# A layer of scans on one Trainium2 core: the difference that closes each scan group moved to GpSimd, and TensorE's state products of group k+2 placed ahead of its outputs of group k

## Chip, cores and metric

The kernel runs on one core of one Trainium2 chip. The metric is device time in microseconds of one execution; lower is better. The kernel before was run three times, with a median of 761.07 us (760.32 to 762.03).

## What is computed

The reference is four blocks in a row over 2 sequences of 1024 tokens with 128 features, each ending in a residual sum and a layer norm: a state-space layer, a mixture of 64 small experts, two attention blocks, and a second mixture of experts. The change touches only the state-space layer:

```python
x, z = jnp.split(jnp.einsum('bld,ed->bel', hidden_states, in_proj_w), 2, axis=1)
x = _silu(causal_conv(x, conv_w) + conv_b)
K = 2.0 * jnp.real(jnp.einsum('hn,hnl->hl', C * dB, jnp.exp(dtA[:, :, None] * ell)))
y = irfft(rfft(x) * rfft(K))[..., :L] + D_skip * x
out = jnp.einsum('bel,de->bld', y * _silu(z), out_proj_w)
```

It has 256 channels with 16 complex states each. The kernel doesn't use a transform. It cuts the 1024 positions into 32 blocks of 32 (Q = 32, NJ = 32). Inside a block the convolution with K is a product with a small Toeplitz matrix. Between blocks each complex state is carried by a recurrence over the 32 blocks.

## The kernel before

The channels are worked off in NG = 8 groups of 8 channels times 4 row quarters. For group k:

- TensorE, `to_states(k)` (lines 426 to 441): 64 products with weights EU and 64 with EV, 32x32 weights on 64 columns each, give the block sums u and v in banks 0 or 1 and 2 or 3, by the parity of k. Each is 128x512 floats. It raises uv_ready. From k = 2 on it waits until VectorE has read the pair of two groups before (uv_used).
- VectorE, `dve_ssm` (lines 672 to 716): four multiplications of u and v (each in PSUM) by the cosines and sines of the block turns (lines 698 to 701), a sum and a difference (703, 704), two scans (706, 707), two multiplications that turn the result back (708, 709), and the difference of these two (712), which writes the state hc[k % 2] and raises state_ready. A `link` after an instruction makes the engine wait for that instruction's own completion before it issues the next. After group 0 it also transposes the second half of the inputs (716).
- GpSimd, `pool_ssm` (lines 488 to 498): fills the decay factors of the scans, rho_g[k % 2], with one copy and one small memset. From k = 2 on it waits for the state of group k-2.
- TensorE, `to_outputs(k)` (lines 443 to 460): 32 products with the Toeplitz taps TP and 32 with F1 on the states hc, into bank 4 or 5. It waits for the state of group k, for the taps (a DMA, at k = 0 and 4) and, from k = 2 on, for the copy of the outputs of group k-1.
- TensorE, `gates` (line 415): for k < 6, one product of 128x512 for the gate z.
- ScalarE: copies the outputs out of PSUM (line 549, y_copied) and applies silu to the gate (536).

TensorE's instructions are in program order. Before the loop stand to_states(0), two gates, four products for the taps, and to_states(1). The loop (lines 468 to 477) then issues to_states(k+1) for k from 1 to 6, to_outputs(k), and a gate. VectorE's program order is group after group, then `turn_back(0)` (transpose, line 677), `gate(0)` (four products, 684), `turn_back(1)`, which waits for the copy of the outputs of group 7, `gate(1)`, and the sum with the residual (724). TensorE's output projection (483) and the first layer norm (lines 277 to 329) come next. SyncE waits for the outputs of group 7 before it starts two loads of weights of the mixture (lines 780, 781); the second of them releases GpSimd's splitting of weights (234, 235), which runs beside VectorE's part of the norm (311, 312, 329).

Of the kernel before, what the change touches and what calls it, by code (L numbers as in the profile page):

```python
# [11 lines left out]
B, L, DM = 2, 1024, 128  # L12
# [6 lines left out]
NJ = L // Q  # L19
GC = 8  # L20
NG = MH * 32 // GC
# [146 lines left out]
def build(nc, dram, out):  # L168
# [3 lines left out]
    ADD, SUB, MUL = ALU.add, ALU.subtract, ALU.mult  # L172
    stack = ExitStack()

    def sem(name):
        return stack.enter_context(nc.semaphore(name))
# [4 lines left out]
    with stack:  # L181
# [22 lines left out]
        def place(at, *shape, dt=f32):  # L204

            n = int(np.prod(shape))
            words = n // (2 if dt == bf16 else 1)
            assert at + words <= AREA, (at, shape)
            v = arena[:, at:at + words]
            if dt != f32:  # L210
                v = v.bitcast(dt)
            names = "abcd"[:len(shape)]
            return v.rearrange(f"p ({' '.join(names)}) -> p {' '.join(names)}",
                               **{k: s for k, s in zip(names, shape)})
# [99 lines left out]
        def dve_norm(dve, k, rms):  # L314
# [21 lines left out]
        at = MH * T  # L336
# [15 lines left out]
        hc = [place(at + 512 * n, GC, B, NJ) for n in range(2)]; at += 1024  # L352
        par_state = place(at, 6, 64); at += 384
        d_skip = place(at, 64); at += 64
        small = place(at, 28, 64); at += 28 * 64
        tmpw = [work[:, n * 2112:(n + 1) * 2112] for n in range(4)]
        v2, m2, s2, h2 = (w.rearrange("p (c l) -> p c l", l=Q + 1) for w in tmpw)
        xq = work[:, 0:MH * T].rearrange("p (m b c) -> p m b c", m=MH, c=32)
# [13 lines left out]
        uv_ready, uv_used, state_ready, y_ready, y_copied = (  # L372
            sem(n) for n in ("uv_ready", "uv_used", "state_ready", "y_ready", "y_copied"))
        gated, out_ready = sem("gated"), sem("out_ready")

        def sp_ssm(sp):
            sp.dma_start(par_state, dram["par_state"].rearrange("p (a b) -> p a b", a=6)).then_inc(par_in, 16)
# [22 lines left out]
        def pe_ssm(pe):  # L400

            pe.wait_ge(h_in, 48)
            pe.wait_ge(w_conv_ready, 3)
            for n in range(MH * NCH):
                m, c = n // NCH, n % NCH
                at = WIN + c % 2 * CH
                for k in range(4):
                    ins = pe.matmul(bank[n][:, :], w_conv[:, k, 128 * m:128 * m + 128],  # L408
                                    xn[:, c // 2, at + k - 3:at + k - 3 + CH], start=(k == 0), stop=(k == 3))
                ins.then_inc(xz_ready, 1)  # L410

            def gates(n, b):

                m, c = n // NCH, n % NCH
                pe.matmul(bank[b][:, :], w_in[:, 128 * m:128 * m + 128], xn_tok(c), start=True, stop=True)\
                    .then_inc(xz_ready, 1)

            def taps(n):

                pe.wait_ge(f_ready, n // 2 + 1)  # L420
                if n == 0:
                    pe.wait_ge(xz_out, MH * NCH)
                pe.matmul(bank[4 + n][0:4, :], const(K_SEL, 4), F1[:, 16 * n:16 * n + 16, 0:Q],
                          start=True, stop=True).then_inc(taps_ready, 1)

            def to_states(k):

                m, c0 = k // 4, GC * (k % 4)
                pe.wait_ge(e_ready, m + 1)
                pe.wait_ge(xq_ready, m + 1)  # L430
                if k == 1:
                    pe.wait_ge(xz_out, 10)
                if k >= 2:
                    pe.wait_ge(uv_used, k - 1)
                for w, b0 in ((EU, 0), (EV, 2)):
                    for c in range(GC):
                        for g in range(4):
                            r = slice(32 * g, 32 * g + 32)
                            ins = pe.matmul(bank[b0 + k % 2][r, 64 * c:64 * c + 64], w[r, 32 * m + c0 + c, :],
                                            xq[r, m, :, c0 + c], start=True, stop=True)  # L440
                ins.then_inc(uv_ready, 1)

            def to_outputs(k):
                m, c0 = k // 4, GC * (k % 4)
                pe.wait_ge(state_ready, k + 1)
                if k % 4 == 0:
                    pe.wait_ge(toeplitz_in[m], 16 * 4)
                if k >= 2:
                    pe.wait_ge(y_copied, k - 1)
                for c in range(GC):  # L450
                    mc = 32 * m + c0 + c
                    for g in range(4):
                        r = slice(32 * g, 32 * g + 32)
                        o = bank[4 + k % 2][r, 64 * c:64 * c + 64]
                        pe.matmul(o, TP[r, mc, :], xq[r, m, :, c0 + c], start=True, stop=False)  # L455
                    for g in range(4):
                        r = slice(32 * g, 32 * g + 32)
                        o = bank[4 + k % 2][r, 64 * c:64 * c + 64].rearrange("p (b j) -> p b j", b=B)[:, :, 1:NJ]
                        ins = pe.matmul(o, F1[r, mc, 1:Q + 1], hc[k % 2][r, c, :, 0:NJ - 1], start=False, stop=True)  # L459
                ins.then_inc(y_ready, 1)  # L460

            to_states(0)
            gates(8, 1)
            gates(9, 3)
            for n in range(4):
                taps(n)
            to_states(1)
            for k in range(NG):
                if 1 <= k < NG - 1:
                    to_states(k + 1)  # L470
                to_outputs(k)
                if k < 6:
                    if k < 2:
                        pe.wait_ge(taps_copied, k + 3)
                    else:
                        pe.wait_ge(xz_out, k + 9)
                    gates(10 + k, 6 + k % 2)
            pe.wait_ge(wout_in, 16)
            pe.wait_ge(y_copied, NG)
            for m in range(MH):  # L480
                for c in range(NCH):
                    pe.wait_ge(gated, NCH * m + c + 1)
                    ins = pe.matmul(bank[4 + c][:, :], w_out[:, 128 * m:128 * m + 128], sz[:, m, tok(c)],
                                    start=(m == 0), stop=(m == MH - 1))
                    if m == MH - 1:
                        ins.then_inc(out_ready, 1)

        def pool_ssm(pool):
            pool.wait_ge(xy_ready, 1)
            for k in range(NG):  # L490

                if k >= 2:
                    pool.wait_ge(state_ready, k - 1)
                at = 32 * (k // 4) + GC * (k % 4)
                r = rho_g[k % 2]
                link(pool, pool.tensor_copy(r.rearrange("p (c n) -> p c n", c=GC),
                                            spread(RHO[:, at:at + GC], 2, B * NJ)))
                pool.memset(r.rearrange("p (s j) -> p s j", j=NJ)[:, :, 0:1], 0.0).then_inc(rho_ready, 1)

        def act_ssm(act):  # L500
            def silu_x(n):
# [170 lines left out]
        def dve_ssm(dve):  # L672
# [13 lines left out]
            for k in range(NG):  # L686


                m, c0 = k // 4, GC * (k % 4)
                cj = spread(cos_j[:, 32 * m + c0:32 * m + c0 + GC, :], 2, B)  # L690
                sj = spread(sin_j[:, 32 * m + c0:32 * m + c0 + GC, :], 2, B)
                g4 = "p (c b j) -> p c b j"
                pa4, pb4, pc4, pd4 = (v.rearrange(g4, c=GC, b=B) for v in (pa, pb_, pc, pd))
                uk, vk = (bank[b0 + k % 2][:, :].rearrange(g4, c=GC, b=B) for b0 in (0, 2))
                if k >= 1:
                    dve.wait_ge(state_ready, k)
                dve.wait_ge(uv_ready, k + 1)
                dve.tensor_tensor(pa4, uk, cj, MUL)
                dve.tensor_tensor(pb4, vk, sj, MUL)
                dve.tensor_tensor(pc4, vk, cj, MUL)  # L700
                dve.tensor_tensor(pd4, uk, sj, MUL).then_inc(uv_used, 1)
                dve.wait_ge(uv_used, k + 1)
                dve.tensor_tensor(pa, pa, pb_, ADD)
                link(dve, dve.tensor_tensor(pc, pc, pd, SUB))
                dve.wait_ge(rho_ready, k + 1)
                dve.tensor_tensor_scan(pb_, rho_g[k % 2], pa, 0.0, MUL, ADD)
                link(dve, dve.tensor_tensor_scan(pd, rho_g[k % 2], pc, 0.0, MUL, ADD))
                dve.tensor_tensor(pa4, pb4, cj, MUL)
                link(dve, dve.tensor_tensor(pc4, pd4, sj, MUL))
                if k >= 2:  # L710
                    dve.wait_ge(y_ready, k - 1)
                dve.tensor_tensor(hc[k % 2], pa4, pc4, SUB).then_inc(state_ready, 1)  # L712
                if k == 0:
                    dve.wait_ge(f_ready, 2)
                    dve.wait_ge(xz_out, MH * NCH)
                    dve.transpose(xq[:, 1].rearrange("p b c -> p (b c)"), u[:, 1, :]).then_inc(xq_ready, 1)
# [1196 lines left out]
```

## Time and profile before

| | |
|---|---|
| median of 3 runs | 761.07 us |
| profiled execution | 757.71 us |
| its span | 755.9 us |
| TensorE matmul busy | 610.1 us (81%) |
| VectorE busy | 453.7 us (60%) |
| ScalarE busy | 402.5 us (53%) |
| GpSimd busy | 119.8 us (16%) |
| chain that ended last, by engine | PE 52%, DVE 24%, issue 8%, ACT 7%, DMA 4%, POOL 3% |

PE is TensorE, DVE VectorE, ACT ScalarE, POOL GpSimd. The shares are of the span, over all stages. The eight scan groups fill the stretch from 55 to 124 us of it, so only that stretch and what follows on it are looked at closely. The profiled execution is 3.36 us shorter than the median of the runs.

### The profile page before, as it was taken

Reading aid. Unit: us, or ns where it says so; the run is one execution under the profiler, and the core shown is the slowest. Engines: PE = TensorE matmul, PEld = TensorE weight load, DVE = VectorE, ACT = ScalarE, POOL = GpSimd, SP = SyncE. Lnnn points to the kernel's source line nnn. Section 1 sums busy time; section 2 is a strip of 40 time slices with the busy share of each in tenths; the row PEclk is TensorE's granted clock in tenths of the full one; section 3 lists DMA queues with packets and bytes.
Section 4 is the critical chain, followed back from the end, with each engine's and each line's share of the span. In section 5 each row is a group of like instructions: output and inputs, shape, how many; then the busy total and the mean of one; then the engine's idle time right before and its main releaser. Section 6 shows DMA issues by size and latency. Waiting matters only on the chain.

```text
span 755.9 us, 12006 instructions
## 1 busy us (share of the span) xinstructions
PE 610.1 (81%) x4672; PEld 331.6 (44%) x4672; DVE 453.7 (60%) x927; ACT 402.5 (53%) x514; POOL 119.8 (16%) x132
## 2 busy tenths in 40 slices
PE   3978996889999997797999999949599955068990
PEld 1436775445888883142222222214233325057770
DVE  8999999883887877584130222256615675006665
ACT  4721110744777777446999999943466533023330
POOL 0100000760000003012000000000500001723654
PEclk9997998999999999787999999988699986579996
DMA  5007002100000006015500000000561101162521
GB/s 199 0 3 161 16 5 74 54 0 1 1 0 1 1 1 260 13 50 194 185 19 1 29 29 1 22 7 21 172 213 69 37 19 32 49 226 84 168 91 35
DMA packets 33405, 48.11 MB, mean 64 GB/s; under 512 B 13885, under 2 KB 20029, under 8 KB 32541
## 3 DMA queue, kind: packets, MB, share of 16 engines
q1 hardware_dynamic: 29332, 36.26, 14.8%
q0 software_dynamic: 3632, 10.90, 4.3%
q8 instruction: 37, 0.61, 0.3%
q10 hardware_dynamic: 384, 0.20, 0.1%
q14 instruction: 20, 0.16, 0.1%
HBM read 34.80 MB, written 10.34 MB: 60 GB/s over the span
## 4 chain that ended last, share of the span: by engine, by line
PE 52%; DVE 24%; issue 8%; ACT 7%; DMA 4%; POOL 3%; SPq 2%; ACTq 0%; POOLq 0%; DVEq 0%
PE banks L1408 5%; ACT work L1440 4%; PE banks L240 4%; PE banks L1647 4%; PE banks L241 4%; PE banks L242 4%; PE banks L1394 3%; PE banks L1657 3%; DVE work L312 2%; PE banks L1465 2%; PE banks L1469 2%; DVE work L311 2%; PE banks L1384 2%; PE banks L1484 2%; POOL x_sorted L1736 2%
## 5 line engine op out<-in xcount | busy, mean ns | idle before, releaser
L1440 ACT ACTIVATE work<-banks 128x1536 f32<-128x1536 f32 x96 | 133.0, 1462 | 8.5 <-PE banks L1394 8.2
L1526 DVE COPY arena<-banks 128x512 f32<-128x512 f32 (+2 forms) x40 | 23.4, 584 | 114.5 <-PE banks L1408 80.6
L1408 PE MATMUL banks<-work,arena 128*32 128x512 f32 x576 | 76.3, 604 | 0.0
L927 ACT ACTIVATE arena<-banks,w_m_b 128x512 f32<-128x512 f32 x64 | 44.1, 690 | 29.5 <-PE banks L242 29.5
L990 DVE TENSOR_TENSOR arena<-arena,banks 128x512 f32<-128x512 f32 x64 | 43.9, 688 | 18.9 <-ACT arena L927 18.5
L240 PE MATMUL banks<-half 128*128 128x512 f32 x128 | 52.2, 408 | 1.3 <-DVE half L903 1.3
L1394 PE MATMUL banks<-half 32*128 32x512 f32 x288 | 48.3, 495 | 3.9 <-ACT work L1440 2.7
L241 PE MATMUL banks<-half 128*128 128x512 f32 x128 | 49.9, 390 | 0.0
L242 PE MATMUL banks<-half 128*128 128x512 f32 x128 | 49.9, 390 | 0.0
L1070 POOL TENSOR_TENSOR half<-work,half 128x512 fp32r<-128x512 f32 x10 | 13.6, 1355 | 224.3 <-ACT half L1254 224.3
L1516 ACT ACTIVATE work<-banks 128x688 f32<-128x688 f32 (+1 forms) x48 | 35.5, 739 | 24.8 <-PE banks L1469 24.5
L1394 PEld LDWEIGHTS banks<-half 32*128 32x128 f32 x288 | 18.0, 181 | 60.4 <-ACT work L1440 44.1
L903 DVE TENSOR_TENSOR half<-arena,half 128x512 fp32r<-128x512 f32 x64 | 43.8, 685 | 0.2
L1696 ACT ACTIVATE arena<-banks 128x256 f32<-128x256 f32 x15 | 5.7, 383 | 70.2 <-PE banks L1635 70.2
L1795 DVE SCALAR_TENSOR_TENSOR arena<-banks,arena 128x128 f32<-128x128 f32 x30 | 9.1, 347 | 54.4 <-PE banks L1667 39.5
L1537 DVE RECIPROCAL arena<-arena 128x128 f32<-128x128 f32 (+2 forms) x32 | 30.3, 946 | 19.2 <-DMA arena<-arena 19.2
L936 ACT ACTIVATE half<-arena 128x512 fp32r<-128x512 f32 x64 | 39.9, 624 | 2.1 <-DVE arena L990 2.1
L408 PE MATMUL banks<-xn,arena 128*128 128x512 f32 x64 | 30.7, 644 | 12.6 <-DVE arena L608 12.6
L1647 PE MATMUL banks<-arena 128*128 128x256 f32 x120 | 30.7, 402 | 6.1 <-ACT arena L1696 6.1
L549 ACT ACTIVATE work<-banks 128x512 f32<-128x512 f32 x8 | 4.8, 597 | 57.9 <-PE banks L459 57.9
L1745 POOL DMA_INDIRECT out<-arena x30 | 29.2, 973 | 35.1 <-DVE arena L1827 28.4
L455 PE MATMUL banks<-work,arena 32*32 32x64 f32 x512 | 23.7, 284 | 11.7 <-DVE arena L712 8.3
(283 smaller groups left out, 1264.6 us busy)
## 6 DMA issues: line engine op xcount, KB each, us to landing
half<-q_parts SPq DMA_DIRECT2D x32, 256.0 KB, 3.8
q_parts<-half SPq DMA_DIRECT2D x16, 256.0 KB, 4.0
arena<-in_rope SPq DMA_DIRECT2D x2, 1536.0 KB, 8.3
arena<-arena SPq DMA_DIRECT2D x48, 64.0 KB, 2.1
half<-k_parts SPq DMA_DIRECT2D x16, 128.0 KB, 2.9
x_sorted<-in_empty SPq DMA_DIRECT2D x1, 1950.0 KB, 14.1
arena<-x_sorted SPq DMA_DIRECT2D x15, 130.0 KB, 3.5
w_m_w<-in_m_w SPq DMA_DIRECT2D x1, 1280.0 KB, 5.4
```

Of the source, the lines that this page charges most:

```text
L240: pe.matmul(o, wh, xh, start=start, stop=False)
L241: pe.matmul(o, wh, xl, start=False, stop=False)
L242: return pe.matmul(o, wl, xh, start=False, stop=stop)
L903: eng.tensor_tensor(low, hidw[n % 3], high.bitcast(f32), SUB).then_inc(split_done, 1)
L927: act.activation(hid[(n + 1) % 3], bank[(n + 1) % 3][:, :], ACT.Silu, bias=m1_b1[:, kb:kb + 1])\
L936: act.activation(h_halves[m % 3][0], hidw[m % 3], ACT.Copy).then_inc(high_done, 1)
L990: dve.tensor_tensor(hidw[n % 3], hid[(n + 1) % 3], bank[spread_bank[n % 3]][:, :], MUL)\
L1394: ins = pe.matmul(bank[s % 6].rearrange("p (h q) -> p h q", h=4), k_rows[0][r, b, 128 * kt:128 * kt + 128], q_rows[r, b, :, q0:q0 + 128], ...
L1408: ins = pe.matmul(bank[6 + o % 2][32 * kv:32 * kv + 32, :], vt[0][:, NQT * b + kt, kv, :], ring(4 * u + kv, 1), start=(kt == 0), stop=(kt ...
L1440: act.activation(ring(3 * m, 3).rearrange("p (k c) -> p k c", k=3), banks[:, b:b + 3, :], ACT.Exp, scale=HD ** -0.5).then_inc(exp_done, 1)
L1516: act.activation(p, banks[:, 2 * hp:2 * hp + 2, 0:4 * w], ACT.Exp, scale=HD ** -0.5).then_inc(exp_done, 1)
L1647: ins = pe.matmul(bank[2 + 2 * (j % 2) + k // 2][:, SL * (k % 2):SL * (k % 2) + SL], w_slice[j % NW][:, 128 * k:128 * k + 128], xt[j % 2], ...
```

## The change

The two products that turn the scans back (708, 709) are written to two buffers of their own, qa and qc, that lie over rows of `small` that are no longer read. GpSimd takes their difference for groups 0 to 6, and VectorE keeps it for group 7. A new semaphore, products_ready, tells that the products of a group are there; VectorE waits for it where it waited for state_ready before the next group, and ahead of line 708 it waits until GpSimd has taken the difference of the group before. GpSimd fills rho of group k+2 after its difference of group k, and of groups 0 and 1 ahead of the loop. TensorE issues to_states(k+2) ahead of to_outputs(k) for k from 0 to 5.

```diff
--- before.py
+++ after.py
@@ -352,7 +352,8 @@
         hc = [place(at + 512 * n, GC, B, NJ) for n in range(2)]; at += 1024
         par_state = place(at, 6, 64); at += 384
         d_skip = place(at, 64); at += 64
-        small = place(at, 28, 64); at += 28 * 64
+        small = place(at, 28, 64)
+        qa, qc = place(at, GC * B * NJ), place(at + 20 * 64, GC * B * NJ); at += 28 * 64
         tmpw = [work[:, n * 2112:(n + 1) * 2112] for n in range(4)]
         v2, m2, s2, h2 = (w.rearrange("p (c l) -> p c l", l=Q + 1) for w in tmpw)
         xq = work[:, 0:MH * T].rearrange("p (m b c) -> p m b c", m=MH, c=32)
@@ -372,6 +373,7 @@
         uv_ready, uv_used, state_ready, y_ready, y_copied = (
             sem(n) for n in ("uv_ready", "uv_used", "state_ready", "y_ready", "y_copied"))
         gated, out_ready = sem("gated"), sem("out_ready")
+        products_ready = sem("products_ready")
 
         def sp_ssm(sp):
             sp.dma_start(par_state, dram["par_state"].rearrange("p (a b) -> p a b", a=6)).then_inc(par_in, 16)
@@ -466,8 +468,8 @@
                 taps(n)
             to_states(1)
             for k in range(NG):
-                if 1 <= k < NG - 1:
-                    to_states(k + 1)
+                if k + 2 < NG:
+                    to_states(k + 2)
                 to_outputs(k)
                 if k < 6:
                     if k < 2:
@@ -486,16 +488,25 @@
                         ins.then_inc(out_ready, 1)
 
         def pool_ssm(pool):
-            pool.wait_ge(xy_ready, 1)
-            for k in range(NG):
-
-                if k >= 2:
-                    pool.wait_ge(state_ready, k - 1)
+
+            def fill(k):
+
                 at = 32 * (k // 4) + GC * (k % 4)
                 r = rho_g[k % 2]
                 link(pool, pool.tensor_copy(r.rearrange("p (c n) -> p c n", c=GC),
                                             spread(RHO[:, at:at + GC], 2, B * NJ)))
                 pool.memset(r.rearrange("p (s j) -> p s j", j=NJ)[:, :, 0:1], 0.0).then_inc(rho_ready, 1)
+
+            pool.wait_ge(xy_ready, 1)
+            fill(0)
+            fill(1)
+            for k in range(NG - 1):
+                pool.wait_ge(products_ready, k + 1)
+                if k >= 2:
+                    pool.wait_ge(y_ready, k - 1)
+                pool.tensor_tensor(hc[k % 2].rearrange("p c b j -> p (c b j)"), qa, qc, SUB).then_inc(state_ready, 1)
+                if k + 2 < NG:
+                    fill(k + 2)
 
         def act_ssm(act):
             def silu_x(n):
@@ -690,10 +701,10 @@
                 cj = spread(cos_j[:, 32 * m + c0:32 * m + c0 + GC, :], 2, B)
                 sj = spread(sin_j[:, 32 * m + c0:32 * m + c0 + GC, :], 2, B)
                 g4 = "p (c b j) -> p c b j"
-                pa4, pb4, pc4, pd4 = (v.rearrange(g4, c=GC, b=B) for v in (pa, pb_, pc, pd))
+                pa4, pb4, pc4, pd4, qa4, qc4 = (v.rearrange(g4, c=GC, b=B) for v in (pa, pb_, pc, pd, qa, qc))
                 uk, vk = (bank[b0 + k % 2][:, :].rearrange(g4, c=GC, b=B) for b0 in (0, 2))
                 if k >= 1:
-                    dve.wait_ge(state_ready, k)
+                    dve.wait_ge(products_ready, k)
                 dve.wait_ge(uv_ready, k + 1)
                 dve.tensor_tensor(pa4, uk, cj, MUL)
                 dve.tensor_tensor(pb4, vk, sj, MUL)
@@ -705,11 +716,14 @@
                 dve.wait_ge(rho_ready, k + 1)
                 dve.tensor_tensor_scan(pb_, rho_g[k % 2], pa, 0.0, MUL, ADD)
                 link(dve, dve.tensor_tensor_scan(pd, rho_g[k % 2], pc, 0.0, MUL, ADD))
-                dve.tensor_tensor(pa4, pb4, cj, MUL)
-                link(dve, dve.tensor_tensor(pc4, pd4, sj, MUL))
-                if k >= 2:
+                if k >= 1:
+                    dve.wait_ge(state_ready, k)
+                dve.tensor_tensor(qa4, pb4, cj, MUL)
+                dve.tensor_tensor(qc4, pd4, sj, MUL).then_inc(products_ready, 1)
+                if k == NG - 1:
+                    dve.wait_ge(products_ready, NG)
                     dve.wait_ge(y_ready, k - 1)
-                dve.tensor_tensor(hc[k % 2], pa4, pc4, SUB).then_inc(state_ready, 1)
+                    dve.tensor_tensor(hc[k % 2], qa4, qc4, SUB).then_inc(state_ready, 1)
                 if k == 0:
                     dve.wait_ge(f_ready, 2)
                     dve.wait_ge(xz_out, MH * NCH)
```

## Rows read from the trace of the kernel before

**Rows 1.** Chain of waits, stretch 106 to 116 us: start us, us, engine and line

```profile
107.16 0.40 PE banks L455 x8
...
110.71 1.14 PE banks L415 x2
111.86 3.68 PE banks L439 x124
115.63 0.69 DVE arena L698
```

**Rows 2.** Timeline of VectorE: start us, duration us, line, shapes, idle time before it

```profile
62.64 0.69 DVE L712 TENSOR_TENSOR arena<-arena 128x512 f32<-128x512 f32 x1
63.25 2.31 DVE L716 STREAM_TRANSPOSE work<-arena 128x2048 f32<-128x2048 f32 x1
...
65.48 0.65 DVE L698 TENSOR_TENSOR arena<-banks,arena 128x512 f32<-128x512 f32 x1
...
74.04 0.69 DVE L698 TENSOR_TENSOR arena<-banks,arena 128x512 f32<-128x512 f32 x1 [0.36 <-PE banks L439]
...
82.32 0.69 DVE L698 TENSOR_TENSOR arena<-banks,arena 128x512 f32<-128x512 f32 x1
...
84.84 0.69 DVE L703 TENSOR_TENSOR arena<-arena 128x512 f32<-128x512 f32 x1
...
89.15 0.68 DVE L709 TENSOR_TENSOR arena<-arena 128x512 f32<-128x512 f32 x1
89.87 0.69 DVE L712 TENSOR_TENSOR arena<-arena 128x512 f32<-128x512 f32 x1
90.59 0.69 DVE L698 TENSOR_TENSOR arena<-banks,arena 128x512 f32<-128x512 f32 x1
...
123.18 0.69 DVE L712 TENSOR_TENSOR arena<-arena 128x512 f32<-128x512 f32 x1
...
128.54 2.30 DVE L677 STREAM_TRANSPOSE arena<-work 128x2048 f32<-128x2048 f32 x1
```

**Rows 3.** Timeline of GpSimd, and line 1060 by itself (duration ns min/median/max)

```profile
90.62 0.61 POOL L496 COPY arena<-arena 128x512 f32<-128x512 f32 x1 [7.48 <-DVE arena L712]
...
L1060 POOL TENSOR_TENSOR X<-X,work x4: 1264/1266/1267, 543.4 to 547.0; 128x512 f32<-128x512 f32 x4
```

**Rows 4.** Timelines of VectorE and GpSimd; line 312 by itself (ns min/median/max)

```profile
144.21 0.68 DVE L311 SCALAR_TENSOR_TENSOR work<-banks,work 128x512 f32<-128x512 f32 x1
144.92 1.04 DVE L312 SCALAR_TENSOR_TENSOR work<-work 128x512 f32<-128x512 f32 x1
...
143.82 1.60 POOL L235 TENSOR_TENSOR half<-arena,half 128x512 fp32r<-128x512 f32 x1
145.36 1.07 POOL L234 CAST half<-X 128x512 fp32r<-128x512 f32 x1
...
L312 DVE SCALAR_TENSOR_TENSOR work<-work x30: 691/693/1649, 142.2 to 628.2; 128x512 f32<-128x512 f32 x30
```

**Rows 5.** Timeline of TensorE's matmuls

```profile
57.80 3.73 PE L439 MATMUL banks<-work,arena 32*32 32x64 f32 x128
...
64.92 0.43 PE L455 MATMUL banks<-work,arena 32*32 32x64 f32 x8 [3.39 <-DMA arena<-taps]
...
82.34 0.40 PE L455 MATMUL banks<-work,arena 32*32 32x64 f32 x8 [0.81 <-DVE arena L712]
...
85.08 1.12 PE L415 MATMUL banks<-xn,arena 128*128 128x512 f32 x2
86.13 3.70 PE L439 MATMUL banks<-work,arena 32*32 32x64 f32 x128
```

**Rows 6.** Busy time in two stretches: PE, PEld, DVE, ACT, POOL, granted clock (PEclk), DMA

```profile
100.00:104.00 4.00, 4.00 (x136) 3.15 (x128) 3.93 (x7) 1.19 (x2) 0.00 (x0) 1.00 0.01 4
...
107.00:111.00 4.00, 3.84 (x129) 3.68 (x130) 3.90 (x8) 0.23 (x1) 0.73 (x2) 0.57 0.01 2
```

**Rows 7.** Timeline of ScalarE

```profile
127.57 0.60 ACT L549 ACTIVATE work<-banks 128x512 f32<-128x512 f32 x1 [8.22 <-PE banks L459]
```

## Prediction made before the changed kernel was run

> **What bounds the kernel now.** I read the chain of waits first, and of it only the stretch of the scan groups. It stays on VectorE from group 2 to group 6 and leaves it once: TensorE's outputs of one group, then a gate, then the state products that group 7 starts on [rows 1]. The timeline of VectorE shows why. From one L698 to the next, 82.32 to 90.59, are 8.27 us, and its instructions follow each other without an idle gap [rows 2]. It idles in only two places of the loop: 0.36 us before group 2 (start 74.04) [rows 2], and before group 7 (start 115.63), in both for L439. From group 1's start at 65.48 to group 7's at 115.63 are 50.15 us, six periods, so 50.15 - 6 x 8.27 = 0.53 us are waits for TensorE. So VectorE sets the pace of this stretch, and a state product that comes late adds to it.
>
> TensorE is not far behind. One turn of its loop is outputs from 82.34 to 85.08 (2.74 us), gate to 86.13 (1.05), state products 3.70 [rows 5]: 7.49 us at the full granted clock of 1.00 (2.4 GHz) [rows 6]. One set of outputs, from 107.16, came at a clock of 0.57 over the stretch [rows 6], so mostly at the lower level of 1.2 GHz, and took 3.55 us to the gate at 110.71 [rows 1]. The state products don't follow the clock much: 3.73 us at 57.80 against 3.70 [rows 5].
>
> **The change part by part.**
>
> VectorE, groups 0 to 6: L712 goes. Before, it started 0.72 us after L709 (89.87 - 89.15), and the next L698 again 0.72 us after it (90.59 - 89.87) [rows 2]. Each gap is one instruction and the wait for its own completion. After the change the next group waits for the completion of L709 in the same way, so one gap of 0.72 us goes from each period: 8.27 - 0.72 = 7.55 us. For group 0 the transpose L716 follows instead; it started 0.61 us after L712 (63.25 - 62.64) [rows 2], will start 0.61 after L709, and 0.72 us goes as well. Seven groups: 7 x 0.72 = 5.04 us. Group 7 keeps its L712 on VectorE; it waits for L709 through a semaphore, as the link did, and costs the same.
>
> GpSimd takes the difference. No subtraction of 128x512 floats stands in this stretch; the nearest row is L1060, the same shape and type, 1.27 us [rows 3]. Its copy for rho takes 0.61 us and started 0.06 us after the end of the VectorE instruction that released it (89.87 + 0.69 = 90.56 to 90.62) [rows 2, 3]. So in a group that starts at S, L709 ends at S + 7.52 (6.83 + 0.69), the difference runs from S + 7.58 to S + 8.85, the copy to about S + 9.50. L712 would have ended at S + 8.24: a state comes 0.6 us later against its own group, which only TensorE's outputs wait for. VectorE's new wait, ahead of L708, is for the difference of the group before: it is there 1.3 us after the group's start, and L709 starts 6.83 us after it, with L708 straight before; two waits before one instruction cost nothing at L698 today (0.72 us, like the link alone). Nothing. Behind this wait stand L708, L709 and the next group, so it would matter at once if GpSimd were late by some 5 us. GpSimd also waits for y_ready of group k-2, which is done long before (below). rho of group k+2 is filled by S + 9.6 and read two groups on. Nothing.
>
> Do both slow each other? In the norm, L312 (both inputs in SBUF) takes 1.04 us beside GpSimd against a median of 0.69, while L311, with one input in PSUM, keeps its 0.68 us although GpSimd's L235 runs from 143.82 to 145.42 beside it; GpSimd's own instructions become longer there, 1.60 and 1.07 us [rows 4]. L698 to L701 have one input in PSUM. They fill the first 2.4 us of the next group, and L703, the first with two inputs in SBUF, starts 2.52 us after L698 (84.84 - 82.32) [rows 2], when GpSimd's copy has ended about 0.55 us ago (9.50 - 7.55 = 1.95). So I take nothing; the bounds are nothing and 0.35 us for each instruction beside it. The Trainium skill, "SBUF — State Buffer", section "Who interferes with whom", has a VectorE instruction with two SBUF inputs contend with a GpSimd one that reads SBUF, the second being blocked until the first ends, and none with a single SBUF input contend. On which instructions grow, the trace agrees; by its full blocking nothing is added to the sum either, as long as the copy ends before L703.
>
> TensorE: to_states(2) starts directly after to_states(1), at about 61.5 (57.80 + 3.73), instead of after the outputs of group 0; its banks were read before. It ends at 65.3, and the outputs of group 0, which waited for the taps until 64.92 [rows 5], start 0.4 us later. Nobody on the path waits for them. From there each turn is outputs(k), gate, to_states(k+3): states of group 3 by about 74 even with slow outputs and a gate of twice 1.05 us (65.3 + 3.55 + 2.1 + 3.75 = 74.7), needed at 79.9. Now the outputs wait for GpSimd: with group 1 starting at 65.48 - 0.72 = 64.76, S(k) = 64.76 + 7.55 (k - 1), the state of group k is there at S(k) + 8.9. TensorE's 7.49 us fit under 7.55. The states of group 7 end at about 104.5 and are wanted at S(7) = 110.06. Both waits for L439 vanish: 0.53 us.
>
> No DMA is moved, and SyncE's two loads keep their distance to the last outputs.
>
> **The sum.** Before, from group 1's start to L712 of group 7: 123.18 - 65.48 = 57.70. After: seven periods, 52.85. With group 0: 57.70 - 52.85 + 0.72 = 5.57 us, which is 7 x 0.72 + 0.53. Behind it: VectorE started its second transpose at 128.54, and the last copy of outputs ended at 128.17 (127.57 + 0.60) [rows 2, 7]; both move with L712 of group 7, so the rest shifts as a whole. Against the profiled execution 757.71 - 5.57 = 752.14. The median of the runs shown is 3.36 us longer; taking the same difference off it, 761.07 - 5.57 = 755.50.
>
> **Rivals.**
>
> *A, slower: GpSimd's reads lengthen L698 to L701 as they lengthen L312.* GpSimd is busy for 1.9 us after each group, under three to four of these. At 0.35 us each, three and a half give 1.23 us, 0.51 more than the 0.72 saved; seven groups, less the 0.53: 3.0 us slower, 764.1. It decides from the point where the four together lose 0.80 us in a group. For it: L312. Against: L311, and line 698 itself, at 0.69 us with GpSimd's copy beside it today (90.59 and 90.62) [rows 2, 3]. 5 in 100.
>
> *B, the copy runs into L703.* If the difference takes 1.60 us and the copy 1.07 [rows 4], the copy ends 2.75 us after the group's start, L703 starts at 2.52 and grows by up to 0.35: 6 x 0.35 = 2.1 us, 757.6. Against: nothing that lengthens GpSimd runs beside it. 6 in 100. By the blocking in the Trainium skill, "SBUF — State Buffer", "Who interferes with whom", L703 would instead wait out the 0.23 us that are left of the copy: 1.4 us in six groups, 756.9.
>
> *C, TensorE becomes the bound.* At the low clock throughout, a turn is 3.55 + 2.1 + 3.75 = 9.40 us. From 65.3 the states of group 7 end at 65.3 + 5 x 9.40 = 112.3, 2.2 us after VectorE wants them, and the outputs of group 6, after outputs 5 and a gate, end at 112.3 + 3.55 + 2.1 + 3.55 = 121.5 where the state of group 7 is there at 120.6: some 3.1 us lost, 758.6. For it: the stretch at 0.57. Against: it is one of several turns, and the others ran at 1.00 with TensorE idling more than it will. 5 in 100.
>
> *D, later stages give it back or nothing changes*, through another pattern of clock or transfers: 761. No wait in the rows points there. 3 in 100.
>
> **How the numbers follow.** The sum has 81 in 100 and gives 755.5. Its own spread is that of the runs, about 1 us on either side, and up to 0.7 us more if the last outputs come at the higher clock (3.55 against 2.74). I stretch the range to take in B and C: 753.6 to 758.6. 0.2% of this time is 1.5 us, about what can be told from no change. Faster by more: the sum, B and C, less a little for what I can't see, 0.90; slower by more: A and half of D, 0.06; same 0.04.
>
> **What would show it.** In the profile after: L698 every 7.55 us, 0.72 after L709, no idle time for L439; GpSimd's subtraction at 1.27 us, 0.06 after L709; L698 to L701 still at 0.60 us from start to start, L703 at 0.69; to_states(2) at 61.5; L712 once on VectorE, at 117.6; the last outputs at 118.3; and from there a constant shift. Longer L698 to L701 mean A, a longer L703 B, idle time for L439 or the outputs of group 6 still running at 118.3 mean C. A gain outside 3 to 7.5 us makes the prediction wrong.

## The result and the profile after

The changed kernel took 752.88 us (median of 4 runs, 751.14 to 754.61), beside 761.55 for the kernel before (4 runs, 760.32 to 763.1): ratio 0.9885, 95% interval 0.9855 to 0.9915. That is 8.7 us less, between 6.5 and 11. The sign was forecast; the time lies 0.7 us under the range. Two repeats of the same kernel, further below, give 6.6 and 6.0 us less. The profiled execution took 753.31 us with a span of 751.5; against the one of before that is 4.4 us. An execution more than 1.5% above the fastest of the same kernel counts as slow and is left out of comparisons, which matters only for the shortened kernels further below.

The timeline of VectorE after the change. Lines moved: 709 to 712, 714, 715, 717, 718, 721 and 722 are 698 to 701, 703, 704 and 706 to 709 of before; 726 is the old 712, now for group 7 alone; 688, 695 and 738 are 677, 684 and 724. On TensorE, 441, 457 and 485 are 439 (state products), 455 (outputs) and 483 (output projection).

```profile
61.96 0.69 DVE L722 TENSOR_TENSOR arena<-arena 128x512 f32<-128x512 f32 x1
62.56 2.30 DVE L730 STREAM_TRANSPOSE work<-arena 128x2048 f32<-128x2048 f32 x1
64.79 0.65 DVE L709 TENSOR_TENSOR arena<-banks,arena 128x512 f32<-128x512 f32 x1
...
71.58 0.69 DVE L722 TENSOR_TENSOR arena<-arena 128x512 f32<-128x512 f32 x1
72.30 0.69 DVE L709 TENSOR_TENSOR arena<-banks,arena 128x512 f32<-128x512 f32 x1
...
74.82 0.69 DVE L714 TENSOR_TENSOR arena<-arena 128x512 f32<-128x512 f32 x1
...
79.85 0.69 DVE L709 TENSOR_TENSOR arena<-banks,arena 128x512 f32<-128x512 f32 x1
...
110.05 0.69 DVE L709 TENSOR_TENSOR arena<-banks,arena 128x512 f32<-128x512 f32 x1
...
117.60 0.69 DVE L726 TENSOR_TENSOR arena<-arena 128x512 f32<-128x512 f32 x1
118.21 2.31 DVE L688 STREAM_TRANSPOSE arena<-work 128x2048 f32<-128x2048 f32 x1
...
129.44 1.48 DVE L738 TENSOR_TENSOR X<-X,banks 128x512 f32<-128x512 f32 x2 [1.64 <-PE banks L485]
```

From 72.30 to 79.85 are 7.55 us, and no L709 has an idle time in front of it: both waits of before are gone. Group 7's difference is issued at 117.60 instead of 123.18 [rows 2]: 5.58 us. But the wait in the last row is new: the residual sum now waits 1.64 us for TensorE's output projection, where the trace of before has no wait of more than 0.17 us, so from here the lead is smaller. GpSimd's timeline beside it:

```profile
72.35 1.27 POOL L507 TENSOR_TENSOR arena<-arena 128x512 f32<-128x512 f32 x1 [7.61 <-DVE arena L722]
73.56 0.61 POOL L496 COPY arena<-arena 128x512 f32<-128x512 f32 x1
```

The difference starts 0.08 us after the end of L722 and takes 1.27 us; the copy ends at 74.17, 0.65 us ahead of L714. L709 keeps its 0.69 us beside it. TensorE's timeline:

```profile
57.09 7.23 PE L441 MATMUL banks<-work,arena 32*32 32x64 f32 x256
64.75 0.40 PE L457 MATMUL banks<-work,arena 32*32 32x64 f32 x8 [0.43 <-DMA arena<-taps]
...
111.42 0.40 PE L457 MATMUL banks<-work,arena 32*32 32x64 f32 x8 [1.26 <-POOL arena L507]
...
118.35 0.44 PE L457 MATMUL banks<-work,arena 32*32 32x64 f32 x8 [4.12 <-DVE arena L726]
```

The states of groups 1 and 2 run in one piece before the taps arrive, and the outputs of group 6 now wait for GpSimd. Where the 1.64 us come from stands in the busy times by stretch (PE, PEld, DVE, ACT, POOL, then the granted clock, DMA share, GB/s):

```profile
115.00:118.00 3.00, 0.00 (x0) 0.00 (x0) 2.93 (x5) 0.00 (x0) 0.00 (x0) 0.78 0.00 0
118.00:122.00 4.00, 3.58 (x128) 3.35 (x128) 3.97 (x5) 0.00 (x0) 0.00 (x0) 0.50 0.00 0
122.00:124.00 2.00, 1.30 (x2) 0.81 (x3) 2.00 (x3) 0.60 (x1) 0.00 (x0) 0.50 0.44 82
124.00:126.00 2.00, 2.00 (x3) 0.69 (x3) 1.97 (x3) 0.00 (x0) 0.00 (x0) 0.50 1.04 439
```

TensorE idled before the last outputs, as it did before the change, but this time the projection's first products too ran at 0.50 (1.2 GHz). In the profile of before they ran at the full level:

```profile
128.00:130.00 2.00, 1.73 (x4) 0.87 (x5) 2.00 (x3) 0.17 (x1) 0.00 (x0) 1.00 0.64 180
```

### The profile page after: what moved, and what is told of

Its sections match the earlier page's. It is cut to its first block, busy times and chain, and to the rows that moved or that the text cites. A ratio compares the mean times of both kernels' runs of the same rounds, so it can differ in the third digit from the quotient of the medians.

```text
span 751.5 us, 12013 instructions
## 1 busy us (share of the span) xinstructions
PE 611.5 (81%) x4672; PEld 332.9 (44%) x4672; DVE 449.8 (60%) x920; ACT 402.4 (54%) x514; POOL 126.7 (17%) x139
## 4 chain that ended last, share of the span: by engine, by line
PE 50%; DVE 25%; issue 10%; ACT 7%; DMA 3%; POOL 3%; SPq 1%; ACTq 0%; POOLq 0%; DVEq 0%
PE banks L1422 5%; ACT work L1454 4%; PE banks L240 4%; PE banks L1661 4%; PE banks L241 4%; PE banks L242 4%; PE banks L1408 3%; PE banks L1671 3%; DVE work L312 2%; PE banks L1479 2%; PE banks L1483 2%; DVE work L311 2%; PE banks L1398 2%; PE banks L1498 2%; POOL x_sorted L1750 2%
## 5 line engine op out<-in xcount | busy, mean ns | idle before, releaser
L1739 POOL DMA_INDIRECT arena<-in_experts,arena x15 | 14.7, 982 | 101.9 <-DVE arena L1791 90.0
```

## Experiments

**The same kernel again, twice.** No edit.

> The changed kernel itself, timed again in more rounds. Theory 1 (the whole gain is the 5.57 us that the scan stretch gives, and the rest of the 8.7 us between the medians is the scatter of later stages from one execution to the next): 5 to 6.5 us below the kernel before, about 755.5. Theory 2 (about 3 us more come from somewhere after the scans, as a lasting effect of the change): 8 to 9 us below.

Measured: 754.29 us (6 runs, 752.16 to 756.28) beside 760.86 (29 runs, 757.85 to 764.75); ratio 0.9911 (0.9883 to 0.9939), 6.6 us less (4.6 to 8.9 by the interval). One execution of the kernel before can be 7 us above another.

> The changed kernel once more, for its scatter. Theory 1: 5 to 7 us under the kernel before, and VectorE's line of the scan stretch the same to 0.1 us as in the two traces of it so far (last subtraction at 117.6), while the time behind 125 us differs by up to 3 us. Theory 2 (a lasting extra behind the scans): 8 us or more under.

Measured: 754.49 us (6 runs) beside 760.49 (11 runs); ratio 0.9919 (0.9898 to 0.9939), 6.0 us less (4.6 to 7.8). All 16 executions of the changed kernel have a median of 754.4 us. VectorE's last transposes of the stretch start at 118.19 in this trace (118.21 above), and here the projection isn't late: L738 waits 0.17 us once. No repeat gives the 8 us or more of theory 2, and the scan stretch is the same to 0.03 us: the first four executions were on the low side.

**TensorE's order alone.**

```diff
-                if 1 <= k < NG - 1:
-                    to_states(k + 1)
+                if k + 2 < NG:
+                    to_states(k + 2)
```

> Only TensorE's order is changed; VectorE keeps the difference. Theory 1: VectorE's period stays 8.27 us and only its two waits for L439 go, 0.53 us: from 0 to 1 us faster. Theory 2, if the lasting extra comes with TensorE's order: 3 to 4 us faster.

Measured: 760.14 us (12 runs), ratio 0.9985 (0.9967 to 1.0003) to the kernel before: 1.1 us less by the ratio and 0.7 by the medians, with no change just inside the interval. In its trace VectorE waits for no state product, and group 7 starts 0.4 us earlier than in rows 1.

**GpSimd alone**: the reverse of this edit in the changed kernel.

> GpSimd takes the difference, TensorE's order is the old one. By the rows, outputs of group k-1 then start 1.35 us after VectorE starts group k (the state comes at S + 8.9), and the states of group k+1 follow them: 1.35 + 2.74 + 1.05 + 3.70 = 8.85 us after that start. So VectorE's period is 8.85 us, longer than the 8.27 of before, with about 1.3 us of waiting for the state products in each group from group 4 on: L712 of group 7 near 124.6, 1 to 2 us slower than before. Rival: the two halves of the change are independent, and this half alone gives its 5.0 us.

Measured: 761.65 us (12 runs), ratio 1.0003 (0.9985 to 1.0021). The half that removes 5.04 us from VectorE gives nothing without the other. The wait comes as worked out, though not in every group. VectorE's waits for the state products (us in all, number, longest), then its timeline:

```profile
DVE arena L709 <- PE banks L441: 8.1, 4, 2.7
```

```profile
83.44 0.69 DVE L709 TENSOR_TENSOR arena<-banks,arena 128x512 f32<-128x512 f32 x1 [2.71 <-PE banks L441]
90.98 0.69 DVE L709 TENSOR_TENSOR arena<-banks,arena 128x512 f32<-128x512 f32 x1
100.82 0.69 DVE L709 TENSOR_TENSOR arena<-banks,arena 128x512 f32<-128x512 f32 x1 [2.32 <-PE banks L441]
...
118.12 0.69 DVE L709 TENSOR_TENSOR arena<-banks,arena 128x512 f32<-128x512 f32 x1 [2.23 <-PE banks L441]
```

From group 3 on every second group waits for 2.2 to 2.7 us, instead of each for 1.3. From 83.44 to 100.82 are 17.38 us for two groups, 8.69 each (expected 8.85). Group 7's difference is issued at 125.67, 2.5 us later than in rows 2.

**The work put back on VectorE.**

```diff
+                if k < NG - 1:
+                    dve.wait_ge(products_ready, k + 1)
+                    link(dve, dve.tensor_tensor(pa, qa, qc, SUB))
```

> The changed kernel, with a useless subtraction of the same size put back on VectorE behind the products of groups 0 to 6 (its completion waited for). Theory 1: the period is 8.27 us again, 5.04 us of the gain are gone, and 0 to 1 us against the kernel before is left. Theory 2 (a lasting extra from somewhere else): 3 to 4 us faster than before.

Measured: 760.34 us (12 runs), ratio 0.9994 (0.9977 to 1.001). VectorE's timeline:

```profile
73.97 0.69 DVE L709 TENSOR_TENSOR arena<-banks,arena 128x512 f32<-128x512 f32 x1
82.25 0.69 DVE L709 TENSOR_TENSOR arena<-banks,arena 128x512 f32<-128x512 f32 x1
...
123.52 2.30 DVE L688 STREAM_TRANSPOSE arena<-work 128x2048 f32<-128x2048 f32 x1
```

The period is 8.28 us again and the transpose behind group 7 starts 5.31 us later than in the changed kernel (118.21). Nearly all of the gain is gone, although GpSimd still takes the difference and TensorE keeps its new order. So the gain is VectorE's time in the scan groups.

**The kernel before, profiled again.**

> The kernel before itself, profiled once more. Theory 1 (scatter of later stages): its scan stretch is the one shown, L712 of group 7 at 123.2, and what differs lies behind 125 us; the execution shown, 757.71 us, was among the shortest of this kernel, so a second one should be 1 to 5 us longer, all of it behind 125 us. Ratio 1.000. Rival: the scan stretch itself varies by microseconds between executions.

Measured: 760.95 us (12 runs), ratio 0.9999 (0.9974 to 1.0024); its profiled execution took 762.50 us, 4.8 more than the one shown. The rival is partly right. VectorE's timeline in it:

```profile
82.60 0.69 DVE L698 TENSOR_TENSOR arena<-banks,arena 128x512 f32<-128x512 f32 x1 [0.50 <-PE banks L439]
...
99.65 0.69 DVE L698 TENSOR_TENSOR arena<-banks,arena 128x512 f32<-128x512 f32 x1 [0.53 <-PE banks L439]
...
116.70 0.69 DVE L698 TENSOR_TENSOR arena<-banks,arena 128x512 f32<-128x512 f32 x1 [0.54 <-PE banks L439]
...
124.25 0.69 DVE L712 TENSOR_TENSOR arena<-arena 128x512 f32<-128x512 f32 x1
...
135.79 0.69 DVE L724 TENSOR_TENSOR X<-X,banks 128x512 f32<-128x512 f32 x1 [1.34 <-PE banks L483]
```

Three waits for the state products, 1.6 us, where the first trace has two of 0.6 together; L712 of group 7 is 1.07 us later than in rows 2. The projection is late in this trace of the old kernel too (1.34 us). But 3.4 of the 4.8 us arise near the end of the kernel (see the last point on why the prediction missed). TensorE's timeline shows what came before one of the waits:

```profile
94.10 1.78 PE L415 MATMUL banks<-xn,arena 128*128 128x512 f32 x2
95.81 3.70 PE L439 MATMUL banks<-work,arena 32*32 32x64 f32 x128
102.08 1.13 PE L415 MATMUL banks<-xn,arena 128*128 128x512 f32 x2
```

The gate at 94.10 took 1.78 us, with a granted clock of 0.51 from 92 to 94 us and 0.64 from 94 to 96; the one at 102.08 took 1.13, at 1.00. The states behind the slow one (95.81 to 99.51) came late for VectorE, whose L698 then starts at 99.65.

**The kernel before, TensorE's order alone and the changed kernel, each cut off behind the state-space layer**, to leave out the scatter of later stages. The edit is the same in all three:

```diff
-            sp_moe1(sp)
-            sp_attn(sp, 0)
-            sp_attn(sp, 1)
-            sp_moe2(sp)
...
+            for n in wts:
+                sp.dma_start(wts[n][:, :], dram[n]).then_inc(m1_in, 16)
+            sp.wait_ge(m1_in, 16 * len(wts))
+            sp.wait_ge(resid_ready, NCH)
+            sp.dma_start(out[0:T, :].rearrange("(p a) d -> p (a d)", p=128), X[:, :]).then_inc(late_in, 16)
...
```

and on the other engines everything behind `pool_ssm`, `pe_ssm`, `act_ssm` and `dve_ssm` is dropped.

> The kernel before, cut off after the state-space layer and its residual sum, with the same loads of weights beside it and one store of the result: the norm, both mixtures and both attentions are left out. The scatter of the later stages is left out with them. About 145 us and what a launch takes; single executions differ by the waits for TensorE's state products, 0.5 us in one trace and 1.6 in the other, so by 1 to 2 us.

> The kernel with TensorE's order alone changed, cut off at the same place. Against the cut kernel before it gives what TensorE's order is worth by itself: 1.1 us or more if waits as in the second trace are usual, 0.5 if those of the first are. Against the cut changed kernel: 5.04 us.

> The changed kernel, cut off at the same place. Against the cut kernel before: if the kernel before usually waits more for TensorE than the execution did from which the sum was made, 6 to 6.7 us less, over 5.57; if 0.53 us was usual, 5.4 to 5.7 less; if the slow first half of the output projection (1.7 us) belongs to the change, 4 to 5 less.

Measured, 6 runs each: before 144.75 us (142.62 to 145.31), TensorE's order alone 142.77 (141.69 to 144.24), the changed kernel 138.64 (136.78 to 138.95). By these medians the whole change gives 6.1 us, the order alone 2.0 and GpSimd on top of it 4.1, where 5.04 was expected. By the rule given with the result only 3, 4 and 4 executions count, with medians of 143.33, 141.80 and 138.57 us: then it is 4.8, 1.5 and 3.2. The 6.1 us would stand for a kernel before that usually waits more for TensorE, the 4.8 for a late projection that belongs to the change. With so few executions that scatter over 2 to 3 us, this experiment doesn't choose between them.

The traces speak for both at once. VectorE waits 1.0 us for the state products in the cut kernel before, and 1.75 us for the late projection in the cut changed kernel; the other two cut traces have no late projection. Over all traces kept, it is late (1.1 to 1.75 us) in four of the five with the faster scan loop and no extra products on TensorE, and in one of the seven whose scan loop takes as long as before or longer. So the late projection may well be a usual cost of the change; that isn't shown.

**TensorE kept busy ahead of the last outputs.**

```diff
+            def busy(n):
+                pe.wait_ge(uv_used, 7)
+                for _ in range(n):
+                    pe.matmul(bank[0][:, :], const(K_MEAN, 128), xn[:, 0, WIN:WIN + CH], start=True, stop=True)
...
+                if k == 6:
+                    busy(2)
+                if k == 7:
+                    busy(3)
                 to_outputs(k)
```

> The changed kernel, with five useless products of 128x512 on TensorE: two ahead of its outputs of group 6, three ahead of those of group 7, where it idles 2.5 and 4.1 us. If the clock of 0.50 over the last outputs and the first half of the output projection, seen in two profiles, comes from this idle time and costs 1.7 us there, the projection's first products run at 1.00, VectorE's wait for them (1.6 us) is gone, and the time is 1 to 2 us under the changed kernel, 7 to 8 under the one before. Rival: the clock falls there whatever TensorE did, or the later stages take it back: same as the changed kernel, 5 to 6.5 under the one before.

Measured: 754.65 us (8 runs, 750.32 to 756.69), ratio 0.9911 (0.9876 to 0.9946): the same as the changed kernel. In the trace the step itself worked:

```profile
118.00:122.00 4.00, 2.97 (x129) 2.67 (x129) 3.97 (x5) 0.60 (x1) 0.00 (x0) 1.00 0.02 4
122.00:124.00 2.00, 1.98 (x5) 1.04 (x6) 2.00 (x3) 0.00 (x0) 0.00 (x0) 1.00 0.74 217
```

The clock is 1.00 where it was 0.50 in every other trace of the changed kernel, and VectorE waits no longer than 0.17 us for the projection. The second repeat has no longer wait either, without extra products, since its clock rose earlier (0.88 from 122 to 124 us). A gain of 1 us would be lost in an interval of 5 us, so whether it lasts stays open.

**Fewer waits on VectorE**: at four places of a group it waits for the completion of the instruction before last. Its core:

```diff
-                dve.wait_ge(uv_used, k + 1)
-                dve.tensor_tensor(pa, pa, pb_, ADD)
-                link(dve, dve.tensor_tensor(pc, pc, pd, SUB))
+                dve.wait_ge(in_place, 5 * k + 1)
+                dve.tensor_tensor(pa, pa, pb_, ADD).then_inc(in_place, 1)
+                dve.wait_ge(uv_used, k + 1)
+                dve.tensor_tensor(pc, pc, pd, SUB).then_inc(in_place, 1)
...
```

> The changed kernel, where VectorE waits for the completion of the instruction before last instead of the last, at four places of each group; each wait cost 0.12 us. If VectorE is still what bounds the stretch: period 7.55 - 0.48 = 7.07 us, L712 of group 7 at 113.8 instead of 117.6, 9 to 10 us under the kernel before. Rival, TensorE has become the bound (its turn is 7.49 us): idle time of VectorE for the state products appears, and L712 comes at 115 or later, less than 2.6 us gained on the changed kernel.

Measured: 750.12 us (6 runs, 748.33 to 752.54), ratio 0.9873 (0.9837 to 0.991), 9.7 us under the kernel before. VectorE's timeline:

```profile
71.49 0.68 DVE L710 TENSOR_TENSOR arena<-banks,arena 128x512 f32<-128x512 f32 x1
...
78.52 0.68 DVE L710 TENSOR_TENSOR arena<-banks,arena 128x512 f32<-128x512 f32 x1
...
113.78 0.69 DVE L734 TENSOR_TENSOR arena<-arena 128x512 f32<-128x512 f32 x1
```

The period is 7.03 us and the last difference comes at 113.78 (expected 7.07 and 113.8), without a wait for TensorE. VectorE was still the bound after the change. This version beats the kernel before. Against the changed kernel it wasn't run side by side, and the intervals of their ratios overlap a little; its median is 4.3 us under that of the 16 executions, and the trace shows 3.8 us at group 7's difference (117.60 to 113.78).

> Both: fewer waits on VectorE and TensorE kept busy. If both expectations hold, 10 to 12 us under the kernel before, about 750. If the useless products come into the way of the outputs of group 6 or 7, which now start earlier, up to 1 us of it is lost.

Both edits together: 750.62 us (6 runs, 747.6 to 753.01), ratio 0.988 (0.9844 to 0.9915), no different from fewer waits alone, although in its trace the wait for the projection is 0.17 us instead of 1.13.

## Why the prediction missed

- **VectorE's period.** 8.27 to 7.55, groups 0 to 6, and 5.58 us at L712 of group 7 against a forecast of 5.57: right, and undone by the payback.
- **GpSimd.** 1.27 us for the difference, no slowing of L698 to L701, the copy over ahead of L703's successor: as forecast. Rivals A and B didn't happen.
- **TensorE.** States ahead, no wait left: as forecast. Rival C didn't happen. With fewer waits, VectorE's period of 7.03 us is even shorter than TensorE's turn in that trace (7.32 us, from the gate at 85.02 to the one at 92.34), yet it never waits, as TensorE's states began well ahead: those of group 7 end at 104.4 and are wanted at 106.6. That the two halves need each other was in the argument only as "a state product that comes late adds to it"; GpSimd alone gave nothing.
- **The step that failed** is the spread put around the sum: "Its own spread is that of the runs, about 1 us on either side". It was taken from three executions of the kernel before, which lie within 1.7 us. The 16 executions of the changed kernel lie within 5.1 us (751.14 to 756.28), the 75 of the kernel before from all comparisons within 8.5 (756.75 to 765.2). The median of the 16 is 754.4, 1.1 us under the forecast and inside the range. The first four came 1.6 us lower still, by the luck of the draw, and that put them outside.
- **The base of the sum** explains a part of the 1.1 us. The kernel before has a median of 760.8 over its 75 executions, not 761.07. And the execution in rows 1 to 7 (757.71 us) is shorter than all but two of them. The term of 0.53 us for TensorE's waits was read in it; the waits are 1.6 us in the second trace and 1.0 in that of the cut kernel, as the old order passes a slow turn of TensorE on to VectorE. The new one doesn't: after the change, the outputs that start at 73.67 are followed by their gate only at 78.52, at a granted clock of 0.72 from 74 to 78 us, and VectorE still keeps its period. 5.04 us and 0.6 to 1.6, less a late projection in most traces, would agree with the 6.0 to 6.6 of the repeats, but their intervals hold 5.57 as well. That this term was usually larger is likely and not shown.
- **Behind the scans** "the rest shifts as a whole" was wrong. The clock at the output projection differs, and with it VectorE's wait: 1.64, 1.50 and 0.17 us in the three traces of the whole changed kernel, 0.17 and 1.34 in the two of before. A loss that the sum left out and a term that may be too small work against each other, so that the sum came so near is partly luck. Nor is the shift constant later, in the two traces compared first: 5.6 us at the transposes, 3.5 at the norm, 2.2 at the first mixture, 4.4 from the first attention on. Most of the scatter comes between the stores into sorted order and the last stage (line 1750's last start to line 1759's first). Two traces of the changed kernel:

```profile
L1759 POOL DMA_INDIRECT out<-arena x30: 963/969/999, 684.9 to 745.2; - x30
L1750 POOL DMA_INDIRECT x_sorted<-arena x16: 965/969/986, 636.4 to 655.5; - x16
```

```profile
L1759 POOL DMA_INDIRECT out<-arena x30: 965/970/999, 686.0 to 746.4; - x30
L1750 POOL DMA_INDIRECT x_sorted<-arena x16: 965/969/986, 635.4 to 654.5; - x16
```

That is 29.4 us (684.9 - 655.5) in the first trace and 31.5 in the third; the second has 31.1. The kernel before has 29.4 in the trace shown and 32.8 in the one taken again, 3.4 of the 4.8 us between these two. What decides it wasn't tried.

## What to carry to other kernels

An engine that bounds a loop can give an instruction away even where its result then comes later; here it paid only when the next engine's work was also queued a turn earlier. Look for both halves. A wait of 0.6 us in one trace was 1.0 and 1.6 in two others: it takes in the slow turns of another engine, so its removal may be worth more than one trace shows. Before a sum is set against a median, ask where in its scatter the profiled execution lies, and make the range at least as wide.

## What the hardware showed that I had not expected

The prediction took 0.35 us for a VectorE instruction with two SBUF inputs beside GpSimd. The rows say something else when both ends are read. After the change, in the norm, VectorE's and GpSimd's timelines:

```profile
141.93 1.65 DVE L329 SCALAR_TENSOR_TENSOR X<-work 128x512 f32<-128x512 f32 x1
```

```profile
141.33 1.70 POOL L235 TENSOR_TENSOR half<-X,half 128x512 fp32r<-128x512 f32 x1
```

GpSimd's subtraction began first and ended at 143.03; L329 ended at 143.58, 0.55 us later. L312 just before shows the same with another overlap:

```profile
138.73 1.12 DVE L312 SCALAR_TENSOR_TENSOR work<-work 128x512 f32<-128x512 f32 x1
```

```profile
138.03 1.27 POOL L235 TENSOR_TENSOR half<-arena,half 128x512 fp32r<-128x512 f32 x1
```

GpSimd's ends at 139.30 and L312 at 139.85, again 0.55 us later, and L312 in rows 4 ends 0.54 us behind its L235 (145.96 and 145.42). By itself each takes 0.69 us. So while both overlap, VectorE's instruction hardly advances: the price isn't a lower rate but the rest of the other instruction, 0.35 to 0.96 us here. That agrees with the exclusive hold which the Trainium skill, "SBUF — State Buffer", section "Who interferes with whom", describes. In the scan groups GpSimd's copy ended 0.65 us ahead of L714, the first instruction there with both inputs in SBUF, so nothing was lost.
